# A macaron block with routed experts: the second FFN in three groups instead of two, one of them run in the middle of attention, and expert places by a scan

## What was changed

The second FFN has groups of 3, 3 and 2 batches, with 31, 31 and 23 expert tiles. The first of these groups runs its tiles between attention's batches 5 and 6; its gathers come due during attention's batches 6 and 7. The other two groups follow attention. The table step of the second FFN comes 2 slots after the last place instead of 6. The relu buffers `ua` of attention no longer share memory with the expert tiles' buffers, so the two waits that guarded them are gone; the memory comes from the router's work buffers, which now lie on `yg`'s side of an overlay, and from a shorter table (`NTMAX` 39 instead of 48). A token's place among the tokens of its expert used nine matmuls a batch (one with a triangular matrix, one with the carry, seven over the earlier tiles of 128 tokens; the first batch of a group has no carry). Now VectorE makes a running sum along the tiles in one scan (instead of a reduction), and one matmul with ones multiplies that sum; the triangular matrix has 1 subtracted so that the tile's own tokens count right.

```diff
-GROUPS = [[[0, 1, 2, 3], [4, 5, 6, 7]], [[0, 1, 2, 3], [4, 5, 6, 7]]]
-NTMAX = 48
+GROUPS = [[[0, 1, 2, 3], [4, 5, 6, 7]], [[0, 1, 2], [3, 4, 5], [6, 7]]]
+NTMAX = 2 * N // ST * max(len(b) for g in GROUPS for b in g) + E - 1
...
+PARTS = [[g for g in GS if g.f == 0], [g for g in GS if g.f == 1][:1], [g for g in GS if g.f == 1][1:]]
+TILES = [[(g, j) for g in part for j in range(g.n_tiles)] for part in PARTS]
+BREAK = 6
-TABLE = [1, 6]
+TABLE = [1, 2]
...
+    def collect(k, part):
+        free = 0
+        for g in PARTS[part]:
+            for b in g.batches:
+                free = max(free, k + g.first_tile - BASE[part] + g.n_tiles + EXP_LAG + 1)
+                comb(free, g.f * B + b)
+                free += 9
...
     for b in range(B):
+        if b == BREAK:
+            experts(base, 1)
+            collect(base, 1)
+            base += len(TILES[1]) + 8
         for name, s in ATT.items():
-            at(base + b * ATT_PERIOD + s, "att", b, name)
+            at(base + s, "att", b, name)
...
+        prep(base + PREP_START, B + b)
+        base += ATT_PERIOD
+    experts(base, 2)
+    collect(base, 2)
-    base += 8 * ATT_PERIOD
-    experts(base, 1)
...
-                    mm(u.t[:, 0:KT * E], tri[:], sel[:], start=True, stop=False)
+                    mm(u.t[:, 0:KT * E], tri[:], by_tile(sel), start=True, stop=False)
                     if not first:
                         pe.wait_ge(carry_done, i)
                         mm(u.t[:, 0:KT * E], ones[:],
                            carry[:].unsqueeze(1).to_broadcast([P, KT, E]), start=False, stop=False)
-                    for t in range(KT - 1):
-                        last = mm(u.t[:, (t + 1) * E:KT * E], ones[:],
-                                  sel[:, t * E:(t + 1) * E].unsqueeze(1).to_broadcast([P, KT - 1 - t, E]),
-                                  start=False, stop=(t == KT - 2))
+                    pe.wait_ge(upto_done, i + 1)
+                    last = mm(u.t[:, 0:KT * E], ones[:], by_tile(upto), start=False, stop=True)
...
-                    if f and s == 1:
-                        act.wait_ge(av_done, 8 * B)
...
-                if n == 0:
-                    for k in range(4):
-                        act.wait_ge(stored[k], 16 * len(range(k, BASE[1], 4)))
...
-                    v.tensor_reduce(red[:], sel[:].bitcast(F32).rearrange("p (t e) -> p e t", e=E), AX.X, ALU.add)\
-                        .then_inc(*route.up())
+                    v.tensor_tensor_scan(upto[:], const[:, K_STEP:K_STEP + KT * E], sel[:].bitcast(F32), 0.0,
+                                         ALU.mult, ALU.add).then_inc(upto_done, 1)
```

More of the change, by code:

```diff
@@ L39 @@
 ST = 256
-GROUPS = [[[0, 1, 2, 3], [4, 5, 6, 7]], [[0, 1, 2, 3], [4, 5, 6, 7]]]
-NTMAX = 48
+GROUPS = [[[0, 1, 2, 3], [4, 5, 6, 7]], [[0, 1, 2], [3, 4, 5], [6, 7]]]
+NTMAX = 2 * N // ST * max(len(b) for g in GROUPS for b in g) + E - 1
 K_ID, K_MARGIN, K_TRI, K_ONES, K_E, K_J = 0, P, P + E * E, 2 * P + E * E, 3 * P + E * E, 3 * P + E * E + E
-NCONST = K_J + NTMAX
+K_STEP = K_J + NTMAX
+NCONST = K_STEP + KT * E
 class Group:
@@ L61, in make_groups @@
     out, k = [], 0
+    tile = 0
     for f in range(2):
-        tile = 0
         for batches in GROUPS[f]:
@@ L72 @@
 GMAX = max(len(g.batches) for g in GS)
-TILES = [[(g, j) for g in GS if g.f == f for j in range(g.n_tiles)] for f in range(2)]
-BASE = [0, len(TILES[0])]
+PARTS = [[g for g in GS if g.f == 0], [g for g in GS if g.f == 1][:1], [g for g in GS if g.f == 1][1:]]
+TILES = [[(g, j) for g in part for j in range(g.n_tiles)] for part in PARTS]
+BASE = [sum(len(tiles) for tiles in TILES[:k]) for k in range(len(TILES))]
+BREAK = 6
 EXP_LAG = 10
@@ L136, in schedule @@
     experts(EXP_START, 0)
-    first, second = [g for g in GS if g.f == 0]
-    for n, b in enumerate(first.batches):
-        comb(EXP_START + first.n_tiles + EXP_LAG + 1 + 9 * n, b)
+    collect(EXP_START, 0)
     base = EXP_START + len(TILES[0]) + 8
     for b in range(B):
+        if b == BREAK:
+            experts(base, 1)
+            collect(base, 1)
+            base += len(TILES[1]) + 8
         for name, s in ATT.items():
-            at(base + b * ATT_PERIOD + s, "att", b, name)
+            at(base + s, "att", b, name)
         for m in range(KT):
-            at(base + b * ATT_PERIOD + SCORE[m], "score", b, m)
+            at(base + SCORE[m], "score", b, m)
             for s in range(2):
[L147 to L151, removed]
-    base += 8 * ATT_PERIOD
-    experts(base, 1)
[L154 to L158, removed]
+                at(base + VALUE[m] + s, "value" if m % 4 + s else "value_first", b, m, s)
+        prep(base + PREP_START, B + b)
+        base += ATT_PERIOD
+    experts(base, 2)
+    collect(base, 2)
     return [sorted(slot, key=lambda stage: rank.index(stage[0])) for slot in slots]
@@ L296, in build @@
         sel = sb("sel", [P, KT * E], F32R)
-        red, carry = sb("red", [P, E]), sb("carry", [P, E], F32R)
+        upto = sb("upto", [P, KT * E], F32R)
+        carry = sb("carry", [P, E], F32R)
         w12 = [sb(f"w12_{i}", [P, 2 * KT]) for i in range(2 * B)]
@@ L307, in build @@
         sa, sbf = sb("sa", [P, N]), sb("sbf", [P, N])
-        diff = sb("diff", [P, KT * E * E])
         here = top[0]
-        ge, gt_ = sb("ge", [1, NTMAX * E]), sb("gt_", [1, NTMAX * E])
         ms = sb("ms", [P, 2, GMAX * KT * E])
         top[0] = here
+        diff = sb("diff", [P, KT * E * E])
+        ge, gt_ = sb("ge", [1, NTMAX * E]), sb("gt_", [1, NTMAX * E])
+        assert 2 * GMAX <= E
         yg = sb("yg", [P, 4, 2, 2, D])
-        assert 2 * NTMAX * E + 2 * GMAX * KT * E <= 16 * D
         xld = [sb(f"xld{k}", [P, ST]) for k in range(4)]
@@ L320, in build @@
         ht = [sb(f"ht{k}", [P, 2 * ST]) for k in range(2)]
-        here = top[0]
         es_h = [sb(f"es_h{k}", [P, ST], F32R) for k in range(2)]
@@ L325, in build @@
         yo = [sb(f"yo{k}", [P, 2, D]) for k in range(4)]
[L326 to L329, removed]
         over = top[0]
@@ L344, in build @@
         vf = sb("vf", [P, KT * HID])
+        ua = [sb(f"ua{k}", [P, N]) for k in range(2)]
         gate = [sb(f"gate{k}", [P, N]) for k in range(2)]
@@ L359, in build @@
         bv_loaded = sem("bv_loaded")
-        spare_done, zero_done, scattered = sem("spare_done"), sem("zero_done"), [sem(f"scattered{k}") for k in range(3)]
+        spare_done, zero_done, scattered = sem("spare_done"), [sem(f"zero_done{g.k}") for g in GS], [sem(f"scattered{k}") for k in range(3)]
         loaded = [sem(f"loaded{k}") for k in range(4)]
@@ L369, in build @@
         xn_done, xna_done, xh_done, lg_done, sl_done = (sem(k) for k in ("xn_done", "xna_done", "xh_done", "lg_done", "sl_done"))
+        upto_done = sem("upto_done")
         sel_done, carry_done, idx_done, tab_done, row_done = (
@@ L412, in x_batch, with by_tile @@
             return t[b].rearrange("(p t) d -> p (t d)", p=P)
+        def by_tile(t):
+            return t[:].rearrange("p (e t) -> p t e", e=E)
         def xn_no(i):
@@ L563, in exp @@
                     pe.wait_ge(hs_done, n + 1)
-                    use["ht", n] = turn(take_turn(f), hs[n % 2][:].rearrange("p k w -> p (k w)"), 4)
+                    use["ht", n] = turn(take_turn(min(f, 1)), hs[n % 2][:].rearrange("p k w -> p (k w)"), 4)
                 if 0 <= s - 7 < len(tiles):
@@ L571, in exp @@
                     pe.wait_ge(before.free, before.freed)
-                    u = use["y", n] = take_turn(f)
+                    u = use["y", n] = take_turn(min(f, 1))
                     for k in range(2):
@@ L974, in prep @@
                         dve.wait_ge(before.full, before.filled)
-                    v.tensor_scalar(te(sel[:]), rk, 2.0, None, ALU.is_lt).then_inc(sel_done, 1)
+                    v.tensor_scalar(by_tile(sel), rk, 2.0, None, ALU.is_lt).then_inc(sel_done, 1)
                     dve.wait_ge(sel_done, i + 1)
-                    v.tensor_reduce(red[:], sel[:].bitcast(F32).rearrange("p (t e) -> p e t", e=E), AX.X, ALU.add)\
-                        .then_inc(*route.up())
+                    v.tensor_tensor_scan(upto[:], const[:, K_STEP:K_STEP + KT * E], sel[:].bitcast(F32), 0.0,
+                                         ALU.mult, ALU.add).then_inc(upto_done, 1)
                 elif name == "place":
                     u = use["prefix", i]
-                    dve.wait_ge(route.sem, route.n)
+                    dve.wait_ge(upto_done, i + 1)
                     dve.wait_ge(u.full, u.filled)
+                    red = upto[:].bitcast(F32).rearrange("p (e t) -> p e t", e=E)[:, :, KT - 1]
                     v.scalar_tensor_tensor(posf[:], erow.unsqueeze(1).to_broadcast([P, KT, E]), float(g.stride),
@@ L988, in prep @@
                             dve.wait_ge(before.full, before.filled)
-                        v.tensor_copy(carry[:], red[:]).then_inc(carry_done, 1)
+                        v.tensor_copy(carry[:], red).then_inc(carry_done, 1)
                     else:
```

(13 more changed lines are left out.)

## What the kernel has to compute

```python
x = x + 0.5 * ffn(layernorm(x))     # first FFN
x = x + attn(layernorm(x))
x = x + 0.5 * ffn(layernorm(x))     # second FFN, same weights

def ffn(x):                          # D=128, H=176, E=8 experts, K=2 per token
    scores = softmax(x @ gate_w.T)
    _, idx = top_k(scores + gate_b, 2)           # weights: the scores of the two chosen
    expert = lambda e: silu((x @ w1[e] + b1[e]) * (x @ w3[e] + b3[e])) @ w2[e] + b2[e]
    return sum(rw[e] * expert(e)) + shared_expert(x)

def attn(x):                         # HID=256, QK=128
    v, gate = split(silu(x @ W_hidden + b_hidden))
    q, k = silu(x @ W_qk + b_qk) * os_weight + os_bias
    return (square(relu(q @ k.T / n)) @ v * gate) @ W_out + b_out
```

## Baseline

| | |
|---|---|
| measured time, median of 3 runs | 1233.58 us (1230.71 to 1236.65) |
| the profiled execution's own time; its span | 1232.34 us; 1230.3 us |
| TensorE (PE) busy | 1040.1 us, 85%, 6064 matmuls |
| VectorE (DVE) busy | 742.5 us, 60% |
| ScalarE (ACT) busy | 550.2 us, 45% |
| GpSimd (POOL) busy | 501.3 us, 41%, 524 instructions |
| chain that ended last, by engine | PE 75%, DVE 9%, issue 6%, POOL 5% |

### One profiled run, no edit

The page is one execution under the profiler, slowest core; times in us unless marked ns, Lnnn a source line. Parts: engine busy times, 40 slices in busy tenths (PEclk is TensorE's granted clock), DMA queues, the critical chain, the costliest instruction groups (busy, mean ns, idle before and its releaser), DMA issues.

```text
span 1230.3 us, 20503 instructions
## 1 busy us (share of the span) xinstructions
PE 1040.1 (85%) x6064; PEld 857.0 (70%) x6064; DVE 742.5 (60%) x2321; ACT 550.2 (45%) x948; POOL 501.3 (41%) x524
## 2 busy tenths in 40 slices
PE   2677599989998899999999999999979889999100
PEld 2566589989998666667676767666669789999000
DVE  5787777655676655867565748564465564576322
ACT  2221245556665454453545454444345555666000
POOL 1276544440675365504040404050413130576576
PEclk9787799999999999999999999999989999999555
DMA  9211223343553111100000101110113233565222
GB/s 368 78 48 46 95 74 101 100 145 104 147 157 102 48 43 39 35 5 31 3 33 1 35 1 39 48 35 1 34 50 98 80 110 112 149 179 155 81 85 73
DMA packets 74282, 97.41 MB, mean 79 GB/s; under 512 B 14273, under 2 KB 62402, under 8 KB 73794
## 3 DMA queue, kind: packets, MB, share of 16 engines
q1 hardware_dynamic: 57794, 62.53, 15.6%
q0 software_dynamic: 16384, 33.59, 9.6%
HBM read 46.77 MB, written 49.28 MB: 78 GB/s over the span
## 4 chain that ended last, share of the span: by engine, by line
PE 75%; DVE 9%; issue 6%; POOL 5%; DMA 2%; ACT 2%; SPq 1%; POOLq 0%; DVEq 0%; ACTq 0%
PE accs L607 18%; PE rp L447 6%; PE rp L449 5%; PE rp L448 5%; POOL yg L1247 5%; PE rp L557 4%; PE rp L558 4%; PE rp L559 4%; PE m L453 3%; PE accs L574 3%; PE rp L500 3%; PE accs L575 3%; PE rp L501 3%; PE accs L453 3%; PE rp L547 3%
## 5 line engine op out<-in xcount | busy, mean ns | idle before, releaser
L1223 POOL DMA_INDIRECT xs<-xn,idx x256 | 253.7, 991 | 481.3 <-DVE idx L1001 407.6
L1247 POOL DMA_INDIRECT yg<-ys,row x256 | 244.0, 953 | 241.9 <-DMA ys<-yo 137.8
L607 PE MATMUL accs<-ua,vf 128*128 128x512 f32 x512 | 236.3, 593 | 0.0
L607 PEld LDWEIGHTS accs<-ua,vf 128*128 128x128 f32 x512 | 95.6, 190 | 82.3 <-issue 75.7
L1100 DVE TENSOR_TENSOR es_l<-rp,es_h 128x256 fp32r<-128x256 f32 x156 | 65.9, 422 | 128.1 <-ACT u L740 120.0
L803 ACT ACTIVATE ua<-rp 128x1024 f32<-128x1024 f32 x64 | 65.5, 1023 | 142.9 <-PE rp L449 134.5
L557 PE MATMUL rp<-wb,es_h 128*128 x312 | 116.7, 374 | 6.1 <-issue 5.4
L1129 DVE SCALAR_TENSOR_TENSOR X<-yg,w,X 128x128 f32<-128x128 f32 x256 | 78.5, 348 | 68.1 <-DMA yg<-ys,row 65.9
L733 ACT ACTIVATE es_h<-rp 128x256 fp32r<-128x256 f32 x156 | 59.7, 383 | 98.3 <-PE rp L559 91.8
L558 PE MATMUL rp<-wb,es_l 128*128 x312 | 102.4, 328 | 0.0
L559 PE MATMUL rp<-wb,es_h 128*128 x312 | 102.2, 328 | 0.0
(11 more groups left out here) (189 smaller groups left out, 2419.1 us busy)
## 6 DMA issues: line engine op xcount, KB each, us to landing
xld<-xs SPq DMA_DIRECT2D x156, 128.0 KB
ys<-yo SPq DMA_DIRECT2D x156, 128.0 KB
X<-x SPq DMA_DIRECT2D x8, 512.0 KB, 16.2
xs<-xn,idx POOLq DMA_INDIRECT x256
xs<-zero SPq DMA_DIRECT2D x32, 128.0 KB
yg<-ys,row POOLq DMA_INDIRECT x256
out<-X SPq DMA_DIRECT2D x16, 256.0 KB
xs<-zero SPq DMA_DIRECT2D x4, 896.0 KB, 14.8
```

The costliest lines, as they stand in the source:

```text
L607: last = mm(acc[k].t, vf[:, cut], half(ua[m % 2], s), start=(j == 0), stop=(j == KT - 1))
L1223: gp.indirect_dma_start(out=xs[g.k], out_offset=at, in_=tile(xn[xn_no(i)], t), in_offset=None)\
L1247: gp.indirect_dma_start(out=yg[:, at % 4, q, j, :], out_offset=None, in_=ys[g.k], in_offset=place)\
```

## Measured

The edit cost 1.6% of the run time.

The changed kernel takes 1253.1 us (median of 4 runs, 1250.14 to 1254.61) against 1232.1 us of the kernel before beside it: a ratio of 1.0163, 95% interval 1.0125 to 1.0201. It is 21 us slower by the medians, where 1212 us and a range of 1196 to 1227 us had been forecast. The profiled execution took 1250.14 us, its span is 1248.0 us.

The account below looks back on a forecast made before the run. TensorE was taken to bound the kernel from about 240 to 1142 us, then GpSimd's gathers; -37 + 17.6 + 13 + 4 - 4 - 3 - 12 = -21 us gave 1212 us, between 1196 and 1227 us.

Parts of the forecast that it names:

- The rest of the sum: All terms besides the added attention-expert transition and prep: tail -37, tiles +17.6, waits -4, group boundary -3, matmuls -12 us.
- the third group: Second FFN in three groups instead of two: tail gives back about 37 us, seven more tiles cost 17.6 us.
- the scan, the waits and the table step: Savings in preps, at removed waits and at a group boundary: 12 us, perhaps 4 us and about 3 us.
- the split's cost: On TensorE: 13 us for going from attention to experts and back once more, 4 us for a prep among tiles.
- The 4 us for preps among tiles: On TensorE: one prep moves from attention, where TensorE never waits, among expert tiles, where it does; costs 4 us.
- The tail: After the last store: 32 gathers instead of 64 save 40 us, some 3 us spill over, about 37 us back.
- Seven more tiles: On TensorE: three groups have 85 expert tiles instead of 78, at 2.52 us a tile, costing 17.6 us.
- The scan: In preps: six 263 ns matmuls go, 1.6 us each prep; nine preps where TensorE is full, about 12 us saved.
- The two removed waits and the earlier table step: Removed waits give back perhaps 4 us; a group boundary readied in time by the table step, about 3 us.
- The rival: Transitions and middle preps stall TensorE twice as long, last gathers pushed back 15 us: about 1244 us; slower given 0.06.

## Review

### Why the prediction was wrong

**The main cause.** Running 31 expert tiles in the middle of attention costs 40 us: with all tiles behind attention and everything else of the change kept, the kernel took 1213.3 us instead of 1253.1 us, 1.5% less than the kernel before. The forecast had put this split at 17 us (13 us for one more change from experts to attention and back, 4 us for a prep among tiles). The error there is 23 us. The rest of the sum, forecast at -38 us, was too good by another 20 us: without the split the kernel gained 18.7 us (1232.0 to 1213.3 us). Of these 20 us some 13 lie in the third group, forecast at -19 us (-37 us of tail, 17.6 us of tiles) and worth 6.6 us, and 7 us in the scan, the waits and the table step, forecast at 19 us and worth 12 us together. The forecast of -21 us became +21 us, and the sign hangs on the split.

**The step that failed: the split's cost.** Its size was read from windows at the two changes of stage, where TensorE idled 8.8 us in the 40 us into attention and 5.3 us in the 20 us out of it. But the weak stretch does not end there. In the kernel before, from the end of attention to the last tile, TensorE is idle for 20.3 us of 252 us, and nearly all of it (18.7 us) lies in the first 131 us, where the last two preps run among the tiles. In the changed kernel the middle stage has its own 23.3 us and the last stage 23.7 us; with all tiles behind attention there is one such stretch, with 23.7 us. The second stretch came whole. The 4 us for preps among tiles stood for one prep, but two moved there, those of batches 4 and 5, and with these two moved on into attention the idle time of the middle stage fell from 23.3 to 6.6 us: so 17 us of it hang on them, and 7 us are left for fill and drain. TensorE's waits in the middle stage (740 to 900 us; total, times, longest) show at what:

```profile
PE rp L553 <- DVE sbf L1022: 6.2, 2, 3.7
PE rp L455 <- DVE u L1113: 5.2, 3, 2.5
PE rp L563 <- issue: 2.4, 6, 0.5
PE rp L508 <- DVE u L1113: 2.3, 2, 1.5
PE rp L553 <- DVE cnt L1037: 2.2, 1, 2.2
```

Tiles and preps use the same result buffers `rp`. A tile's transposes (L553) wait until VectorE has emptied one that holds a prep's product (`sbf`) or the table step's count (`cnt`); a prep's products (L455, L508, the latter of the shared expert) wait until it has emptied one that holds a tile's (`u`). The kernel before has the same two waits at the top of its one such stretch (889 to 1020 us):

```profile
PE rp L547 <- DVE sbf L1020: 4.9, 2, 2.5
PE rp L447 <- DVE u L1111: 3.7, 3, 2.0
```

A second part had been left out altogether: after idle time the clock goes down. Windows of 5 us of the changed kernel (stretch, length, busy TensorE with its matmuls, weight loads, VectorE, ScalarE and GpSimd, then the granted clock, the DMA share and GB/s):

```profile
835.00:840.00 5.00, 1.29 (x7) 0.74 (x5) 4.21 (x15) 1.77 (x3) 0.00 (x0) 1.00 0.15 52
840.00:845.00 5.00, 4.65 (x26) 4.41 (x24) 1.23 (x3) 0.96 (x3) 0.00 (x0) 0.66 0.16 49
...
855.00:860.00 5.00, 2.60 (x21) 2.28 (x19) 4.47 (x15) 1.72 (x4) 3.84 (x4) 1.00 0.32 107
860.00:865.00 5.00, 4.74 (x23) 4.68 (x24) 4.62 (x20) 1.48 (x4) 3.92 (x4) 0.66 0.21 78
```

After a window with 1.3 or 2.6 us of work in 5 us the granted clock of the next is 0.66, a mix of the levels 2.4 and 1.2 GHz, which loses 1.7 us of full speed each time while TensorE is busy. Between the traces with and without the split, from the start of attention to the last tile, the split costs 23.5 us of idle TensorE, about 8 us of clock (an estimate from the granted clock of each stage: 0.96 over 338 us against 0.98 over 270 us) and some 4 us of other slower work; the tail was 1.2 us longer. Attention also began 4.7 us later in the first of the two traces (418.0 against 413.3 us), but that is not the split's: in the kernel with the two preps moved, whose order of work is the same up to there, it began at 413.4 us.

**What is not settled.** That the preps among the middle tiles make the idle time there is shown: without them it was 6.6 us. That this is what the split costs is not: with the preps moved into attention the kernel took 1259.5 us, as VectorE and then TensorE waited for gathers queued behind the preps' scatters, and with the first group's gathers moved behind attention as well 1240.9 us. Some 12 us of the 40 us can be had back by that order; how the other 28 us divide was not separated. Even the 12 us are not seen whole in the traces, where the two profiled executions differ by 5.4 us and TensorE's idle time from attention to the last tile by 4 us (47.2 and 43.2 us).

**The tail, forecast to give back 37 us, gave 28.4 us.** The last group's 32 gathers were right (40 us less), and so was the pace of 1.25 us. The group ahead was not hidden as far as thought. Its 48 gathers need 60 us and were given 23 tiles of 2.52 us (715 matmuls in a full stretch of 90 us, 20 a tile), 58 us. But the first gather started at 1139.8 us, the last store was issued by 1190.0 us, 50 us later, and GpSimd came to the last group at 1200.2 us, 10 us late. TensorE ran only 367 matmuls in these 50 us, the work of 18.4 tiles:

```profile
1139.80:1190.00 50.20, 46.80 (x367) 45.16 (x365) 32.50 (x89) 29.85 (x68) 38.07 (x40) 1.00 0.54 155
```

The rest of the 23 tiles' work had been done before the group ahead had stored its last tile, as several tiles are under way at once. The Trainium skill (Perfetto Trace Analysis, DMA Instruction — SWDGE (GPSIMD)) says that the reported end of such an instruction is when its descriptors are written, not when the data has moved; the trace agrees, with 0.94 us for a gather and 2.52 us until the last one lands.

**Seven more tiles, forecast at 17.6 us, came about as forecast.** With all tiles behind attention, the last expert matmul starts at 1145.9 us with 85 tiles and at 1128.0 us with 78, 17.9 us later (20.5 us if counted from the last value product), and the tail is 29.5 us shorter. The step to three groups pays, 6.6 us by the medians (1219.9 to 1213.3 us).

**The scan, forecast at 12 us, is worth a few microseconds.** With nothing but the scan taken back the kernel took 1224.5 us instead of 1219.9 us, 4.7 us by the medians and 1 us by the ratios to the kernel before. The term had two faults. It multiplied six matmuls by the 263 ns that one is long. In a stream they overlap; a piece of the chain of the kernel before, and the matching place, for a later batch that has no carry, on TensorE's timeline of the kernel with the scan and all tiles behind attention:

```profile
610.61 0.11 PE m L510
610.72 0.76 PE m L513 x7
611.48 1.82 PE accs L607 x4
```

```profile
726.45 0.28 PE L517 MATMUL m<-upto,ones 128*128 128x64 f32 x1
726.56 1.96 PE L609 MATMUL accs<-ua,vf 128*128 128x512 f32 x4
```

Seven take 0.76 us, and the one that replaces them 0.11 us, so 0.65 us a prep goes and not 1.6 us. And it counted nine preps in full stretches of TensorE; six of them lie in attention (547.8 to 860.9 us in the kernel before), the other three among expert tiles, two of these in the weak stretch behind attention. Six in attention are 4 us, and attention became 4.2 us shorter. The Trainium skill (TensorE: Matmul & The Clock Gate, Step-by-step: what each phase is for) says that the drain of one matmul overlaps the fill of the next, so that an isolated one costs more than one in a stream; by that, the trace agrees, with 263 ns of length and 109 ns from one start to the next, weight load included.

**The two removed waits and the earlier table step, forecast at 7 us, are worth about 10 us.** With only these, the buffers and the shorter table left of the change the kernel took 1224.5 us, against 1234.9 us of the kernel before in the same runs (a ratio of 0.9883 to 0.9938). How the 10 us divide among them was not separated. In the kernel before, the relu of attention's first batch waited 8.2 us for the last stores of the tiles; without that wait the value products began at 417.6 us instead of 420.0 us, a difference within the 5 us by which this start varies between traces of the same order of work.

**The rival** in the prediction (both new changes of stage stall twice as long, and the middle group's gathers push the last ones back by 15 us, about 1244 us) had the direction, and in its first half the place; 6 chances in 100 were too few for it. Its second half did not come: the second FFN's gathers together waited 6.3 us for VectorE's adds, and the last ones were late for want of tiles to cover the group ahead.

### What to carry to other kernels

Before a second copy of a stage is put somewhere, charge it with the whole difference between the stage's length and its undisturbed pace in the trace at hand, and credit what leaves the other stage; the windows next to the seam show only a part. Here that was 143 - 78 = 65 us against 463 - 431 = 32 us of shorter attention, 33 us net where the medians say 40 us. A matmul that is dropped from a full stream is worth the distance to the next start, not its own length.

### What the runs showed of the hardware

The granted clock averaged 0.66 over 5 us right after two stretches of 5 us with 1.3 and 2.6 us of TensorE work, and was back at 1.00 in the next 5 us; over its two weak stages, 0.96 each, the changed kernel lost 13.5 us of full speed. GpSimd issued 80 indirect gathers of 128 rows in a row, 1.25 us apart (0.94 us each and 0.30 us between them), both while TensorE was busy (46.8 of the first 50.2 us) and after its last matmul. Matmuls with 8 to 56 columns started 109 ns apart, weight loads included, while each is reported 263 ns long.
